# Down product of a mixture of experts with the weights stationary, transposed back in the next expert

## What was changed

The down product of experts 0 to 6 takes the weights as the stationary operand and the 288 slots as the moving one, so that it comes out transposed (two blocks of 128 columns by 288 slots). ScalarE copies it to SBUF (yT) at the start of the next expert, and TensorE transposes it back in six pieces after that expert's first gate and up block, into the same PSUM bank. VectorE's output moves from before the first h to before the second. The last expert's down product is as before. The gathered rows have four buffers, not three, and the buffers of a path for overflowing slots share memory with others.

```diff
-    RING, RAW, RC = 3, 2, 3
+    RING, RAW, RC, XR = 3, 2, 3, 4
...
-        xg = sb("xg", [P, 3, NB, COLS])
+        xg = sb("xg", [P, XR, NB, COLS])
...
+        yT = sb("yT", [P, KD, CAP])
...
@@ GpSimd
             def gather(e):
 
-                if e >= 3:
-                    pool.wait_ge(y_ready, NB * (e - 2))
+                if e >= XR:
+                    pool.wait_ge(y_ready, NB * (e - XR + 1))
...
-            for e in range(3):
+            for e in range(XR):
                 gather(e)
             used = overflow_tiles(pool)
             for e in range(E - 1):
                 scatter(e)
-                if e + 3 < E:
-                    gather(e + 3)
+                if e + XR < E:
+                    gather(e + XR)
...
@@ ScalarE
+            def evacuate_y(e):
+
+                act.wait_ge(down_done, 2 * e + 2)
+                wait(act, back_done, e)
+                act.activation(yT[:, :, :], pf_y[:, :, 0:CAP], ACT.Copy).then_inc(yT_ready, 1)
+
             for e in range(E):
                 more = e + 1 < E
+                if e > 0:
+                    evacuate_y(e - 1)
                 for i in range(KI):
                     silu(KI * e + i)
...
@@ VectorE
                 for b in range(NB):
                     if e + 1 == E:
                         dve.wait_ge(down_done, 2 * e + b + 1)
-                    elif b != 1:
-                        dve.wait_ge(down_done, 2 * e + (1, 2, 2)[b])
+                    elif b == 0:
+                        dve.wait_ge(back_done, e + 1)
...
             for e in range(E):
                 more = e + 1 < E
-                if e > 0:
-                    output(e - 1)
                 for i in range(KI):
+                    if e > 0 and i == 1:
+                        output(e - 1)
                     if more and i == KI - 1:
                         split_lo(e + 1, 0)
                     product(KI * e + i)
...
@@ TensorE
-            def down(e):
+            def down_transposed(e):
 
                 pe.wait_ge(wlo_ready, 3 * e + 3)
                 wait(pe, y_ready, NB * e)
...
+                for k in range(KI):
+                    pe.wait_ge(hlo_ready, KI * e + k + 1)
+                    for d in range(KD):
+                        at = slice(k * D + d * P, k * D + (d + 1) * P)
+                        hi, lo, y = w_hi[:, e % RING, 2, at], w_lo[:, e % RING, 2, at], pf_y[:, d, 0:CAP]
+                        pe.matmul(y, hi, hT_hi[:, k, 0:CAP], start=(k == 0), stop=False)
+                        pe.matmul(y, lo, hT_hi[:, k, 0:CAP], start=False, stop=False)
+                        i = pe.matmul(y, hi, hT_lo[:, k, 0:CAP], start=False, stop=(k == KI - 1))
+                        if k == KI - 1:
+                            i.then_inc(down_done, 1)
+
+            def back(e):
+
+                pe.wait_ge(yT_ready, e + 1)
+                for b in range(NB):
+                    for d in range(KD):
+                        i = pe.transpose(down_to(e, b)[0:ROWS[b], d * P:(d + 1) * P],
+                                         yT[:, d, b * P:b * P + ROWS[b]], ident[:, :])
+                i.then_inc(back_done, 1)
...
                     half(pf_u[n % 2], e, 1, c, u_done)
+                    if e > 0 and c == 0:
+                        back(e - 1)
                 if e + 1 < E:
                     x_t(e + 1)
-                down(e)
+                    down_transposed(e)
+                else:
+                    last_down()
```

More of the change, by code:

```diff
@@ L116, in gated_block @@
         og = sb("og", [P, 1])
[L117 to L121, removed]
         row = sb("row", [P, T, ROWW])
@@ L129, in gated_block @@
         probsT = sb("probsT", [P, 2, P])
+        of = nxc[:, 0, 0, :]
+        ofT = nxc[:, 0, 1, :].rearrange("p (k t) -> p k t", k=KD)
+        oh_ = nxc[:, 1, :, :].rearrange("p a n -> p (a n)")
+        ohT = xcT[:, :, :].rearrange("p a n -> p (a n)").rearrange("p (k t) -> p k t", k=KI)
+        oy = probs[:, :, :].rearrange("p a n -> p (a n)")
         bn1 = sb("bn1", [P, 2, 2, 6])
@@ L242, in gated_block @@
         row_out = [sem(f"row_out{n}") for n in range(3)]
-        gathered = [[sem(f"gathered{s}_{b}") for b in range(NB)] for s in range(3)]
+        gathered = [[sem(f"gathered{s}_{b}") for b in range(NB)] for s in range(XR)]
         stored = [sem(f"stored{s}") for s in range(2)]
@@ L265, in gated_block @@
             "hhi_ready", "hlo_ready", "down_done", "y_ready")
+        yT_ready, back_done = sems("yT_ready", "back_done")
         (o_gates, o_hot, o_slots, o_idx, o_expert, o_w, o_x, o_fx, o_fxT, o_xT, o_gu, o_silu, o_h, o_hT, o_hT_ready, o_down,
@@ L454, in gather @@
                     pool.indirect_dma_start(
-                        xg[0:n, e % 3, b, :], None, table,
+                        xg[0:n, e % XR, b, :], None, table,
                         bass.IndirectOffsetOnAxis(ap=slot_idx[0:n, at:at + 1], axis=0),
-                        bounds_check=TOK - 1, oob_is_err=False).then_inc(gathered[e % 3][b], 16)
+                        bounds_check=TOK - 1, oob_is_err=False).then_inc(gathered[e % XR][b], 16)
             def scatter(e):
@@ L613, in normalised @@
             def normalised(e, b):
-                act.wait_ge(gathered[e % 3][b], 16 * (e // 3 + 1))
+                act.wait_ge(gathered[e % XR][b], 16 * (e // XR + 1))
                 if b == 0 and e > 0:
                     act.wait_ge(fxT_done, NB + e - 1)
-                r = xg[:, e % 3, b, :]
+                r = xg[:, e % XR, b, :]
                 i = act.activation(fx[:, b, :], r[:, 0:D], ACT.Identity, bias=r[:, D + 1:D + 2], scale=r[:, D:D + 1])
@@ L931, in output @@
                         dve.wait_ge(down_done, 2 * e + b + 1)
-                    elif b != 1:
-                        dve.wait_ge(down_done, 2 * e + (1, 2, 2)[b])
+                    elif b == 0:
+                        dve.wait_ge(back_done, e + 1)
                     if b == 0:
                         wait(dve, stored[e % 2], 16 * NB * (e // 2))
-                    n, r = ROWS[b], xg[:, e % 3, b, :]
+                    n, r = ROWS[b], xg[:, e % XR, b, :]
                     g = slot_gate[0:n, NB * e + b:NB * e + b + 1]
@@ L1222, in half, with last_down @@
                 i.then_inc(ready, 1)
-            def down(e):
+            def down_transposed(e):
                 pe.wait_ge(wlo_ready, 3 * e + 3)
                 wait(pe, y_ready, NB * e)
-                last = e + 1 == E
-                blocks = ((0,), (1,), (2,)) if last else ((0, 1, 2),)
-                for group in blocks:
+                for k in range(KI):
[15 more added lines that the diff above has]
+                i.then_inc(back_done, 1)
+            def last_down():
+                e = E - 1
+                pe.wait_ge(wlo_ready, 3 * e + 3)
+                pe.wait_ge(y_ready, NB * e)
+                for b in range(NB):
+                    y, t = down_to(e, b), slice(b * P, (b + 1) * P)
                     for k in range(KI):
@@ L1234, in down @@
                         hi, lo = w_hi[:, e % RING, 2, at], w_lo[:, e % RING, 2, at]
[L1235 to L1243, removed]
+                        pe.matmul(y, hT_hi[:, k, t], hi, start=(k == 0), stop=False)
+                        pe.matmul(y, hT_hi[:, k, t], lo, start=False, stop=False)
+                        i = pe.matmul(y, hT_lo[:, k, t], hi, start=False, stop=(k == KI - 1))
+                    i.then_inc(down_done, 1)
             for b in range(NB):
```

## What the kernel has to compute

```python
x = hidden_states.reshape(-1, 256)              # after the layernorm
route = jax.nn.sigmoid(x @ router_w)
max_ind = jnp.argmax(route, axis=1)
max_prob = jnp.take_along_axis(route, max_ind[:, None], axis=1)
for e in range(8):
    mask = (max_ind == e)[:, None]
    h = jax.nn.silu(x @ gate_w[e]) * (x @ up_w[e])       # 256 -> 512
    out = out + jnp.where(mask, h @ down_w[e], 0.0)      # 512 -> 256
out = out * max_prob
# x = x + tanh(g_ffn) * out
```

## Where the time went without the edit

| | before |
|---|---|
| median of 3 runs | 168.29 us (168.01 to 168.60) |
| the profiled execution | 166.54 us, its span 164.8 us |
| PE busy | 143.5 us (87%) |
| DVE busy | 110.4 us (67%) |
| ACT busy | 94.5 us (57%) |
| POOL busy | 74.5 us (45%) |

### Profiler output for the unedited kernel

How to read it: one execution, slowest core, us unless ns; L and a number is a source line. 1 busy time by engine, 2 the same in 40 slices (tenths; PEclk the granted TensorE clock), 3 DMA queues, 4 the chain that set the end, 5 groups by cost and what they waited for, 6 DMA issues and landing times.

```text
span 164.8 us, 3158 instructions
## 1 busy us (share of the span) xinstructions
PE 143.5 (87%) x1047; PEld 126.0 (76%) x1047; DVE 110.4 (67%) x291; ACT 94.5 (57%) x221; POOL 74.5 (45%) x119
## 2 busy tenths in 40 slices
PE   7699999898489489979999999999999999998700
PEld 2588999784144169979999999999989989988700
DVE  1638999698879623687596696695695885885300
ACT  3628887648790344585576567559549648624000
POOL 7954474504204774005826717807717624033420
PEclk9879999999957999999999999999999999999995
DMA  4895876699960197038258257266365201002110
GB/s 114 253 324 159 229 227 169 238 278 262 365 207 17 55 262 250 0 130 285 70 195 285 63 186 262 80 219 217 121 200 193 69 1 53 4 0 68 37 41 0
DMA packets 21893, 25.48 MB, mean 155 GB/s; under 512 B 2378, under 2 KB 16722, under 8 KB 21872
## 3 DMA queue, kind: packets, MB, share of 16 engines
q1 hardware_dynamic: 19376, 20.99, 40.5%
q0 software_dynamic: 2048, 4.22, 8.3%
q10 hardware_dynamic: 448, 0.02, 0.2%
HBM read 21.27 MB, written 4.47 MB: 156 GB/s over the span
## 4 chain that ended last, share of the span: by engine, by line
DVE 27%; ACT 19%; issue 18%; PE 16%; DMA 10%; POOL 5%; POOLq 0%; ACTq 0%; DVEq 0%
ACT w_hi L611 8%; DVE h L919 8%; DVE w_lo L898 6%; DVE yo L938 5%; ACT hT_hi L642 5%; DMA xg<-rows_by_token,slot_idx 4%; DMA rows_by_token<-row 4%; PE ps_s L1050 4%; PE ps_w L1035 3%; ACT fxT_hi L631 3%; PE pf_u L1219 2%; PE ps_r L1083 2%; DMA row<-in_x 2%; PE ps_x L1026 2%; POOL xg L454 2%
## 5 line engine op out<-in xcount | busy, mean ns | idle before, releaser
L464 POOL DMA_INDIRECT out<-yo,slot_idx x24 | 23.3, 970 | 47.9 <-DVE yo L938 42.8
L454 POOL DMA_INDIRECT xg<-rows_by_token,slot_idx x24 | 28.2, 1174 | 15.9 <-issue 15.9
L898 DVE TENSOR_TENSOR w_lo<-w_raw,w_hi 128x1024 fp32r<-128x1024 f32 x24 | 28.7, 1223 | 6.8 <-ACT w_hi L611 6.8
L642 ACT ACTIVATE hT_hi<-h 128x288 fp32r<-128x288 f32 x32 | 14.2, 444 | 28.4 <-DVE h L919 27.1
L1238 PE MATMUL pf_y<-w_hi,hT_hi 128*128 128x256 f32 x92 | 26.6, 289 | 1.2 <-DVE hT_lo L924 1.2
L924 DVE TENSOR_TENSOR hT_lo<-h,hT_hi 128x288 fp32r<-128x288 f32 x32 | 14.7, 459 | 17.9 <-ACT hT_hi L642 17.9
L1241 PE MATMUL pf_y<-w_hi,hT_lo 128*128 128x256 f32 x92 | 25.8, 280 | 0.0
L1240 PE MATMUL pf_y<-w_lo,hT_hi 128*128 128x256 f32 x92 | 25.8, 280 | 0.0
L611 ACT ACTIVATE w_hi<-w_raw 128x1024 fp32r<-128x1024 f32 x24 | 24.4, 1050 | 0.0
L1219 PE MATMUL pf_u<-fxT_hi,w_hi 128*128 128x288 f32 x64 | 19.7, 308 | 0.8
L1219 PE MATMUL pf_g<-fxT_hi,w_hi 128*128 128x288 f32 x64 | 19.8, 309 | 0.2
(11 more groups left out here) (184 smaller groups left out, 301.8 us busy)
## 6 DMA issues: line engine op xcount, KB each, us to landing
w_raw<-in_gate_w SPq DMA_DIRECT2D x8, 512.0 KB, 3.5
w_raw<-in_up_w SPq DMA_DIRECT2D x8, 512.0 KB, 4.1
w_raw<-in_down_w SPq DMA_DIRECT2D x8, 512.0 KB, 5.0
row<-in_x SPq DMA_DIRECT2D x8, 256.0 KB, 3.6
ctxT<-in_ctx_t SPq DMA_DIRECT2D x16, 128.0 KB, 3.3
ctx_sb<-in_ctx SPq DMA_DIRECT2D x8, 256.0 KB, 3.5
rows_by_token<-row SPq DMA_DIRECT2D x1, 1032.0 KB, 11.8
rows_by_token<-row SPq DMA_DIRECT2D x1, 774.0 KB, 7.9
```

The costliest lines, as they stand in the source:

```text
L454: pool.indirect_dma_start(xg[0:n, e % 3, b, :], None, table, bass.IndirectOffsetOnAxis(ap=slot_idx[0:n, at:at + 1], axis=0), bounds_check= ...
L464: pool.indirect_dma_start(out_v, bass.IndirectOffsetOnAxis(ap=slot_idx[0:n, at:at + 1], axis=0), yo[0:n, e % 2, b, :], None, bounds_check= ...
L642: act.activation(hT_hi[:, n % KI, 0:CAP], h[:, n % 2, :], ACT.Copy).then_inc(hhi_ready, 1)
L898: dve.tensor_tensor(w_lo[:, s, m, :], w_raw[:, e % RAW, m, :], w_hi[:, s, m, :].bitcast(F32), ALU.subtract).then_inc(wlo_ready, 1)
```

## Measured

New time over old: 1.0105, so slower.

| | before | after |
|---|---|---|
| median of 22 runs each | 168.38 us (165.65 to 170.71) | 169.74 us (167.96 to 172.43) |
| ratio after to before | | 1.0105, 95% interval 1.0064 to 1.0146 |
| the profiled execution | 166.54 us, span 164.8 us | 172.43 us, span 170.7 us |
| PE busy | 143.5 us | 144.9 us |
| ACT busy | 94.5 us | 98.4 us |

The ratio leaves disturbed executions out. The profiled execution of after is among the longest of its kernel: up to the first up block of the second expert it took 77.24 us, that of before 73.09 us. So the two spans are not to be compared whole; the loop, which repeats to 0.03 us within a profile, is. In the loop the granted clock of TensorE is 1.00 in all six profiles.

What follows compares the result with a forecast made beforehand. The prediction took a chain of waits through ScalarE and VectorE to bound the expert loop, with TensorE nearly full. Some 0.1 us six times plus 0.35 us made 0.6 + 0.35 = 0.95 us: 169.1 us, between 167.7 and 170.4.

Steps and rivals of the forecast that it cites:

- The down product lies off the path: Expert loop, TensorE: the shorter down product takes 1.1 us off a place with slack, becoming about 0.7 us waiting for hT_lo.
- the rival, that the loop follows TensorE's own work: Expert loop: TensorE's work falls about 0.45 us an expert, the kernel takes about 165.2 us; faster was given 0.15.
- The copy on ScalarE: Expert loop, ScalarE: the copy of yT, about 0.64 us, fits into idle time before the first silu's product.
- The second h starts where it did: Expert loop, VectorE: same work in another order (first h, hT_lo, three yo), so the second h still starts near 112.30.
- The transposes reach the chain by 0.1 us: Expert loop, TensorE: six transposes net 0.37 us, about 0.3 us is slack, some 0.1 us reaches the chain, six times.
- The last expert: Last expert, which TensorE nearly bounds: the transposes back add 0.35 us.

## Afterwards

### Why the forecast of slower was right, and which terms were off

The main cause: the loop of an expert is a round through ScalarE and VectorE that takes 11.90 us, in which the down product has slack, and the change lengthens that round to 12.08 us in two places of nearly the same length. On VectorE, the first of the four h (silu of the gate block times the up block) now stands where the three output instructions (yo) stood and waits for the up block; on TensorE, the six transposes push the later up and gate blocks back until VectorE waits for them. Over six experts the change costs 72.47 - 71.41 = 1.06 us. Either place alone gives all of it but 0.07 us at most: with only VectorE's order changed on the old kernel six experts took 72.40 us, with only the transposes added to the new down product 72.43 us, and with neither, so with the new down product alone, 71.38 us. (The last two kernels leave the output transposed; only their times are used.)

**The down product lies off the path: right.** The forecast said that the saved 1.1 us of TensorE per expert would turn into a wait for the last low half of h (hT_lo). With the new down product alone TensorE was busy 66.62 us in 72 us of the loop instead of 71.17 us, and the loop stayed at 11.90 us. Forecast was a wait of 0.7 us in one place; measured are 0.52 us there and 0.35 us for the up weights' low half, where the kernel before had a gap of about 0.1 us. So the rival, that the loop follows TensorE's own work, is out, although TensorE was recorded busy 71.17 of 72 us. The Trainium skill, in the page "Perfetto Trace Analysis", section "Identifying the Most-Contended Engine", says that matmul busy time is no good measure of TensorE's distance to its limit, and has one judge its headroom by the matmul work done and by the busy share of the weight loads. The first part agrees here: 71.17 us busy of 72 was no bound. The weight loads did not help either: they fell from 68.39 to 62.39 us in those 72 us, and the time did not move. What told the bound was the chain of waits, in which the down matmuls had no part within the loop. The copy on ScalarE that comes with the new down product cost nothing in the loop, as forecast.

**The second h starts where it did: wrong.** The forecast reasoned that VectorE does the same work in another order and so loses nothing. In the kernel before, the up block's last matmul and VectorE's instructions were:

```profile
109.57 0.30 PE L1221 MATMUL pf_u<-fxT_lo,w_hi 128*128 128x288 f32 x1
```

```profile
109.81 1.25 DVE L938 SCALAR_TENSOR_TENSOR yo<-pf_y,slot_gate,xg 128x256 f32<-128x256 f32 x3
110.98 0.43 DVE L919 TENSOR_TENSOR h<-sl,pf_u 128x288 f32<-128x288 f32 x1
...
113.26 0.46 DVE L924 TENSOR_TENSOR hT_lo<-h,hT_hi 128x288 fp32r<-128x288 f32 x1 [0.51 <-ACT hT_hi L642]
113.64 0.45 DVE L919 TENSOR_TENSOR h<-sl,pf_u 128x288 f32<-128x288 f32 x1
```

The three yo needed only the old down product, which was long done, and began 1.00 us after the first up matmul (109.81 against 108.81), as soon as the low halves of the weights were written. The first h needs the up block, whose last matmul ends some 1.05 us after that start; after the change h began at 1.15 us. So the second h came at 3.67 instead of 3.49 us. This step cost 0.17 us an expert by itself, and the forecast had it at nothing.

**The transposes reach the chain by 0.1 us: right mechanism, too small.** The forecast had them cost TensorE 0.65 us, save a gap of 0.28 us and so delay the later blocks by 0.37 us, of which 0.3 us was slack. With the transposes and the old order, the third up block ended 4.93 us after the first up matmul (115.35 - 110.42). In the kernel before its last matmul was this one:

```profile
113.04 0.30 PE L1221 MATMUL pf_u<-fxT_lo,w_hi 128*128 128x288 f32 x1
```

It ended at 4.53 us (113.34 - 108.81), so the transposes delay the block by 0.40 us. The slack was smaller than it looked. In the kernel before, the third h started 0.30 us after that block's end, but 0.09 us of this is the handover from TensorE to VectorE, which stayed when the h came to wait for the block; the true slack is about 0.21 us. The third h moved from 4.83 to 5.02 us, 0.19 us instead of 0.1.

**The two do not add up.** In the changed kernel the third h starts at 4.98 us, when the chain on VectorE and the third up block are ready within 0.05 us of each other. That is why undoing either one alone brought next to nothing back.

**The last expert: right.** Forecast was 0.35 us. From its first up matmul to its last h the kernel before takes 6.19 us (150.69 - 144.50), the changed one 6.57 us (156.28 - 149.71), 0.38 us more:

```profile
144.50 0.40 PE L1219 MATMUL pf_u<-fxT_hi,w_hi 128*128 128x288 f32 x1
...
150.69 0.45 DVE L919 TENSOR_TENSOR h<-sl,pf_u 128x288 f32<-128x288 f32 x1
```

```profile
149.71 0.40 PE L1229 MATMUL pf_u<-fxT_hi,w_hi 128*128 128x288 f32 x1 [0.35 <-DVE w_lo L908]
...
156.28 0.45 DVE L929 TENSOR_TENSOR h<-sl,pf_u 128x288 f32<-128x288 f32 x1 [0.16 <-PE pf_u L1231]
```

Here the way through TensorE is the longer one: the last h waits 0.16 us for the up block. The transposes with the old order also give 6.57 us. The new order without transposes gives 6.33 us, so it costs 0.14 us here too, which the transposes cover.

**The sum, and the luck in it.** Forecast was 0.6 + 0.35 = 0.95 us for the stretch from the first up block of the second expert on. Measured are 1.06 + 0.38 = 1.44 us up to the last scatter's start (162.52 - 77.24 = 85.28 us against 156.93 - 73.09 = 83.84 us). Most of the difference is the transposes' term, 0.17 us six times instead of 0.1. That the forecast left out the cost of VectorE's order hardly shows in its sum, and that was luck: the transposes alone already cost nearly as much as both. The ratio 1.0105 is some 1.8 us, with an interval from 1.1 to 2.5 us, so it agrees with the 1.44. Whether the part before that stretch changes by some tenths, by the fourth buffer or the new place of the buffers in memory, stays open: it differs by more from one profiled execution to the next (72.1 to 77.2 us).

### What to carry to other kernels

An engine that is busy 87% of the whole time, and 71.17 of 72 us in the loop, can have slack at the very place that is made faster: look first whether the instructions to be shortened occur in the chain of waits. Reordering work on the engine that bounds is not free even if the work stays the same; ask of each instruction that moves up what it waits for, and whether what stood there before waited less. When removing either of two suspected causes brings nothing back, remove both: of two paths of equal length each looks innocent as long as the other is there.

### What the runs showed of the hardware

From the end of the last matmul of an up block, as the timeline has it (ends of matmuls are modelled), to the start of the VectorE instruction that waits for it, 0.09 to 0.10 us pass (102.47 to 102.57, 115.35 to 115.44). Here the slack read between these two engines had to be cut by that much. Six transposes of 128 columns follow each other in 0.57 to 0.58 us, though each is recorded at about 0.27 us, and the second matmul behind them comes 0.21 us after the first (102.89 to 103.10) instead of 0.13 us, some 0.08 us more. Of such transposes the Trainium skill, in the page "TensorE: Matmul & The Clock Gate", section "PE-mode transpose", gives about 275 ns for one of 128x128 in bf16 in a kernel; the recorded 272 ns of the fp32 ones here agree, but a row of them costs about 0.1 us each.
